# A sparse graph layer with residual and layer norm: two more row tiles left wholly to the end, x scaled sooner, one norm group for the last two pairs, and six residual additions made on TensorE

**Profiler page.** One profiled execution on the slowest core, in us unless ns is written; L12 is line 12 of the kernel. 1 busy time (PEld: TensorE's weight loads), 2 busy tenths in 40 slices (PEclk: granted clock), 3 DMA queues, 4 the chain that ended last, 5 costly groups with the idle time before them and its releaser, 6 DMA issues.

```text
span 284.1 us, 2974 instructions
## 1 busy us (share of the span) xinstructions
PE 166.3 (59%) x684; PEld 126.8 (45%) x684; DVE 242.9 (85%) x538; ACT 200.9 (71%) x280; POOL 119.2 (42%) x166
## 2 busy tenths in 40 slices
PE   1426346065161999634940998767537897797800
PEld 1314234044141788523830886656425473474600
DVE  0698879999999997998899999798789499999970
ACT  2557777887888897989888677769874936244660
POOL 6001101011042850251062777577767777777300
PEclk9999675565757599875995799999968999999775
DMA  7999999999999999999999999999843434747541
GB/s 225 397 422 415 412 421 419 406 422 421 411 414 405 415 397 418 415 408 406 418 419 397 418 403 396 408 401 398 329 122 93 104 102 130 220 124 223 169 155 42
DMA packets 32346, 93.17 MB, mean 328 GB/s; under 512 B 4035, under 2 KB 16966, under 8 KB 32326
## 3 DMA queue, kind: packets, MB, share of 16 engines
q1 hardware_dynamic: 23542, 76.56, 67.5%
q0 software_dynamic: 4608, 12.59, 14.2%
q10 hardware_dynamic: 4176, 3.80, 3.9%
HBM read 84.54 MB, written 8.39 MB: 327 GB/s over the span
## 4 chain that ended last, share of the span: by engine, by line
DMA 33%; DVE 31%; ACT 14%; issue 11%; PE 5%; SPq 2%; ACTq 1%
DMA s_raw<-in_adj_dram 33%; DVE s_found L661 12%; ACT s_junk L352 7%; DVE s_raw L765 4%; DVE s_raw L762 4%; DVE s_stats L767 4%; PE s_bank L450 3%; ACT s_x_all L333 3%; SPq L268 2%; DVE s_stats L790 1%; ACTq L319 1%; DVE s_reach L682 1%; ACT s_acc L313 1%; ACT s_diag L327 1%; DVE s_raw L708 1%
## 5 line engine op out<-in xcount | busy, mean ns | idle before, releaser
L661 DVE FIND_INDEX8 s_found<-s_ones,s_raw 128x8 uint32<-128x1416 f32 (+1 forms) x96 | 150.8, 1581 | 0.0
L352 ACT ACTIVATE s_junk<-s_raw 128x4120 bf16<-128x4120 f32 x31 | 112.8, 3638 | 29.0 <-DMA s_raw<-in_adj_dram 28.8
L599 POOL DMA_INDIRECT s_ring<-rows,s_lane_idx x94 | 93.6, 996 | 29.8 <-issue 22.3
L450 PE MATMUL s_bank<-s_weights,s_x_cols 128*128 128x256 f32 x128 | 50.6, 564 | 67.6 <-ACT s_x_cols L306 47.1
L450 PEld LDWEIGHTS s_bank<-s_weights,s_x_cols 128*128 128x128 f32 x128 | 35.0, 286 | 77.6 <-issue 65.9
L607 POOL TENSOR_SCALAR s_deg<-s_sums 128x2 f32<-128x2 f32 x15 | 3.3, 220 | 111.3 <-ACT s_junk L352 111.2
L489 PE MATMUL s_bank<-s_acc,s_ident 128*128 128x256 f32 (+1 forms) x122 | 45.1, 453 | 4.2 <-ACT s_acc L370 4.2
L503 PE MATMUL s_bank<-s_ring,s_raw 128*128 128x256 f32 x92 | 25.7, 396 | 9.7 <-DMA s_ring<-rows,s_lane_idx 7.6
L503 PE MATMUL s_bank<-s_ring,s_spread 128*128 128x256 f32 x96 | 28.6, 387 | 0.0
L489 PEld LDWEIGHTS s_bank<-s_acc,s_ident 128*128 128x128 f32 x122 | 23.1, 197 | 7.7 <-ACT s_acc L370 4.7
L503 PEld LDWEIGHTS s_bank<-s_ring,s_raw 128*128 128x128 f32 x92 | 16.2, 192 | 22.6 <-issue 11.8
(11 more groups left out here) (84 smaller groups left out, 176.0 us busy)
## 6 DMA issues: line engine op xcount, KB each, us to landing
s_raw<-in_adj_dram SPq DMA_DIRECT2D x64, 704.0 KB, 11.7
s_raw<-in_adj_dram SPq DMA_DIRECT2D x32, 640.0 KB, 9.2
s_x_all<-in_x_dram SPq DMA_DIRECT2D x8, 512.0 KB, 12.6
out_dram<-s_raw SPq DMA_DIRECT2D x15, 256.0 KB, 3.2
rows<-s_acc ACTq DMA_DIRECT2D x29, 128.0 KB, 7.2
s_ring<-rows,s_lane_idx POOLq DMA_INDIRECT x94, 5.7
rows<-s_acc SPq DMA_DIRECT2D x3, 128.0 KB, 2.4
s_weights<-in_L_gnn_weightr_dram SPq DMA_DIRECT2D x1, 256.0 KB, 8.4
```

Source lines behind the costliest of these rows:

```text
L352: nc.scalar.activation(junk[:, :], raw[:, t % RAW, :], ACT.Abs, accum_out=sums[:, t:t + 1]).then_inc(sum_ok, 1)
L450: i = nc.tensor.matmul(h_banks[m % 2][:, v * C:(v + 1) * C], x_cols[:, m % 2, v * KC + k, :], weights[:, side, k, :], start=(k == 0), stop ...
L599: nc.gpsimd.indirect_dma_start(rows, None, tables[s], bass.IndirectOffsetOnAxis(ap=lane_idx[:, R * NS + s:R * NS + s + 1], axis=0)).then_i ...
L661: return nc.vector.max_index(found[:, t // BATCH % 2, t % BATCH, s, :], ones[:, 0:K], seg_cols(t, s, K))
```

**Timings so far.**

| | us |
|---|---|
| median of 3 runs (lowest to highest) | 285.54 (285.22 to 285.97) |
| the profiled execution, its own time | 285.56 |
| its span in the profile | 284.1 |
| busy: VectorE / ScalarE / TensorE / GpSimd | 242.9 / 200.9 / 166.3 / 119.2 |
| VectorE busy between 225 and 270 us (9 stretches of 5 us) | 4.62 to 4.76 in each |
| the last adj transfer ends | 206.6 |

**Computes.**

```python
A = adj + jnp.eye(N, dtype=adj.dtype)
deg = A.sum(axis=1)
dinv = jnp.where(deg > 0, jax.lax.rsqrt(deg), 0.0)
A = A * dinv[:, None] * dinv[None, :]
R = x[:SIZE_U] @ weightr
D = x[SIZE_U:] @ weightd
h = jnp.concatenate([R, D], axis=0)
out = A @ h + bias
out = jax.nn.leaky_relu(out, negative_slope=0.01)
x = _layernorm(x + out, axis=-1)
```

**Patch.**

- FULL_FROM goes from 24 to 22: tiles 22 and 23 get no visit, and their three segments come in the end stage. Their pair (11) takes the place of pair 12 in the first norm group, and pairs 12 and 13 come sooner. The two tile steps before the last carry eleven gathers of end-stage tiles, where seven were; the list of gathers after the stream (LATE) has 41 entries in both kernels. No visit is then left for the time after the stream, so ScalarE's copy of the last visits (line 370), which stood ahead of its diagonals and its scaling of x (line 333), is gone from there.
- Eight spread matrices of tiles 22 to 25 are built during the stream, into the constant buffer.
- END_GROUPS has five groups in place of six; pairs 14 and 15 are one group. VectorE normalizes both halves of the last pair, where ScalarE did one.
- For six pairs (BY_PE, by their place in the end order) ScalarE writes 0.99 * relu(y) in place of y; then TensorE adds 100 * x to y in PSUM, and VectorE makes 0.01 * (y + 100 x) + 0.99 relu(y) in one operation, in place of two.

```diff
-DIAGS = 12
+DIAGS = 11
-FULL_FROM = 24
+FULL_FROM = 22
-END_GROUPS = ((0, 1, 2, 12), (3, 4, 5, 6), (7, 8, 9, 13), (10, 11), (14,), (15,))
+END_GROUPS = ((0, 1, 2, 11), (12, 3, 4, 5), (13, 6, 7, 8), (9, 10), (14, 15))
-S_FIRST = 36
+S_MORE = 8
+BY_PE = (5, 6, 7, 10, 11, 12)
...
-    ahead = [(R, s) for R in range(FULL_FROM, FULL_FROM + BATCH) for s in range(NS - 1)]
-    order[TILES - 3] = ahead[:AHEAD] + order[TILES - 3]
-    order[TILES - 2] = ahead[AHEAD:-1]
+    ahead = [(R, s) for R in range(FULL_FROM, TILES - BATCH) for s in range(NS - 1)]
+    assert not order[TILES - 3]
+    order[TILES - 3], order[TILES - 2] = ahead[:AHEAD + CAP], ahead[AHEAD + CAP:-1]
...
+    more = [(FULL_FROM + n // 2, n % 2) for n in range(S_MORE)]
+    built = sorted([(R, s) for R, segs in stage_segs[:N_EARLY] for s in segs] + more)
...
             sp.wait_ge(half_ok, 1)
             sp.dma_start(out_v[ENDS[-1] // 2][:, 0, :], z_pair(PAIRS - 1, 0, 1)).then_inc(last_st, 16)
-            sp.wait_ge(y_ok, PAIRS)
+            sp.wait_ge(half_ok, 2)
             sp.dma_start(out_v[ENDS[-1] // 2][:, 1, :], z_pair(PAIRS - 1, 1, 1)).then_inc(last_st, 16)
...
-                nc.scalar.copy(z_pair(k), y_pair(k)).then_inc(u_ok, 1)
+                if k in BY_PE:
+                    nc.scalar.activation(z_pair(k), y_pair(k), ACT.Relu, scale=1.0 - SLOPE).then_inc(u_ok, 1)
+                else:
+                    nc.scalar.copy(z_pair(k), y_pair(k)).then_inc(u_ok, 1)
...
+            def residual(k):
+                R = ENDS[2 * k]
+                pe.wait_ge(xs_ok, R + 2)
+                nc.tensor.matmul(y_pair(k), ident_x[:, :], x_all[:, R:R + 2, :].rearrange("p t n -> p (t n)"),
+                                 start=False, stop=True, skip_group_check=True).then_inc(x_ps, 1)
...
-                for _ in visits_of(t - 2 if t < TILES - 1 else TILES - 3 if t == TILES + 1 else TILES):
+                for _ in visits_of(t - 2):
...
+                if k in BY_PE:
+                    pe.wait_ge(u_ok, k + 1)
+                    residual(k)
...
+            nc.vector.tensor_scalar(ident_x[:, :], ident[:, :], 1.0 / SLOPE, None, ALU.mult).then_inc(ident_ok, 1)
...
+                if k in BY_PE:
+                    n = BY_PE.index(k)
+                    dve.wait_ge(x_ps, n + 1)
+                    nc.vector.scalar_tensor_tensor(zk, y_pair(k), SLOPE, zk, ALU.mult, ALU.add).then_inc(z_ok, 1)
+                    dve.wait_ge(z_ok, n + 1)
...
-            nc.vector.tensor_scalar(z_pair(k, 0, 1), z_pair(k, 0, 1), stat(k, 18), stat(k, 20),
-                                    ALU.mult, ALU.add).then_inc(half_ok, 1)
+            for v in range(2):
+                nc.vector.tensor_scalar(z_pair(k, v, 1), z_pair(k, v, 1), stat(k, 18 + v), stat(k, 20 + v),
+                                        ALU.mult, ALU.add).then_inc(half_ok, 1)
```

More of the change, by code:

```diff
@@ L101, in sparse_path @@
     last_stages = [N_EARLY + n for n, R in enumerate(ENDS) if R in LAST_ROWS]
-    built = sorted((R, s) for R, segs in stage_segs[:N_EARLY] for s in segs)
+    more = [(FULL_FROM + n // 2, n % 2) for n in range(S_MORE)]
+    built = sorted([(R, s) for R, segs in stage_segs[:N_EARLY] for s in segs] + more)
     S_EARLY = len(built)
-    built += [(stage_segs[k][0], s) for k in [*end_stages, *last_stages] for s in stage_segs[k][1]]
+    built += [(stage_segs[k][0], s) for k in [*end_stages, *last_stages] for s in stage_segs[k][1]
+              if (stage_segs[k][0], s) not in more]
     built_at = {g: n for n, g in enumerate(built)}
@@ L125, in sparse_path @@
     ident = sb("ident", [P, P])
+    ident_x = sb("ident_x", [P, P])
     ones = sb("ones", [P, P])
@@ L181, in sparse_path @@
     stored = [sem(f"stored{k}") for k in range(Z_PAIRS)]
+    ident_ok, x_ps, z_ok = sem("ident_ok"), sem("x_ps"), sem("z_ok")
     half_ok, last_st = sem("half_ok"), sem("last_st")
@@ L394, in normal @@
                 act.wait_ge(shift_ok, group_of[k] + 1)
-                for v in range(k // (PAIRS - 1), 2):
+                for v in range(2):
                     i = nc.scalar.activation(z_pair(k, v, 1), z_pair(k, v, 1),
@@ L422, in _ @@
                         turned += 1
-            for k in range(turned, PAIRS):
+            for k in range(turned, PAIRS - 1):
                 while rooted <= group_of[k]:
@@ L479, in own_rows @@
                     else:
-                        pe.wait_ge(u_ok, (at - Y_BUFS - N_EARLY) // 2 + 1)
+                        used = (at - Y_BUFS - N_EARLY) // 2
+                        if used in BY_PE:
+                            pe.wait_ge(z_ok, BY_PE.index(used) + 1)
+                        else:
+                            pe.wait_ge(u_ok, used + 1)
                 if k == 0:
@@ L511, in _ @@
             pe.wait_ge(consts, N_CONSTS)
+            pe.wait_ge(ident_ok, 1)
             turn_x(0)
@@ L741, in _ @@
                 build(stage_segs[k][0])
-            assert n_built == S_EARLY + S_FIRST
             def check_lists():
@@ L760, in sums_of @@
                 zk = z_pair(k)
[L761 to L765, removed]
+                if k in BY_PE:
[3 more added lines that the diff above has]
+                    dve.wait_ge(z_ok, n + 1)
+                else:
+                    dve.wait_ge(u_ok, k + 1)
+                    then(nc.vector.scalar_tensor_tensor(zk, zk, SLOPE, zk, ALU.mult, ALU.max))
+                    R = ENDS[2 * k]
+                    dve.wait_ge(xs_ok, R + 2)
+                    then(nc.vector.tensor_tensor(zk, x_all[:, R:R + 2, :].rearrange("p t n -> p (t n)"), zk, ALU.add))
                 for v in range(2):
```

**After the run.** Run time stayed within half a per cent, up by 0.38%.

The changed kernel took 286.50 us (median of 20 runs, 285.11 to 288.50) and the kernel before 285.61 us (20 runs, 284.48 to 286.78). The ratio is 1.0038, with a 95% interval of 1.0022 to 1.0055: slower by about 1 us, where 2.3 us less was forecast. The profiled execution took 285.11 us, the least of the twenty, with a span of 283.6 us, so its trace shows where the work lies, but not the whole of the loss.

What follows compares the result with a forecast made beforehand. The prediction took VectorE's work to set the end until the last gather bounds it. Gains of 1.2 us and 1.0 us from an earlier store burst sum to 2.2 us, giving 283.3 us, range 281.8 to 284.9.

Steps and rivals of the forecast that it cites:

- GpSimd's gathers: End stage: 40 gathers issued steadily from 213.35 to 264.80 us, about 1.3 us each, their end staying near 266 us.
- The tail from VectorE's last half to the last store: Kernel's end: sums 1.4 us, aggregate, variance and root 0.8, shift 1.0, normalizing 1.1, issues 1.0; last store at about 276.0.
- the way to a slower time: TensorE, with six more matmuls and round trips, falls behind and holds the gathers' ring: 287.5 us; slower given 0.06.
- the 4.4 us: Start of the end stage: VectorE's wait for ScalarE's first copy mostly goes, since x is scaled about 5 us sooner.
- the 4.1 us: End stage: six residual additions of 0.69 us each are removed from VectorE.
- the 1 us: End stage: one shift of five small operations is removed from VectorE, about 1 us.
- some 9 us: VectorE's removed wait, residual additions and shift taken alone; a quarter of it was expected as gain.
- the last gather: End of the gathers: feeds TensorE at 269.59 us; about 1.1 us are free before the gathers bound the end.
- 1.2 us: First term of the 2.2 us gain; the last store goes at about 276.0 us, where it went at 277.16.
- a burst of stores: Beside the last gather: stores come some 10 us sooner, giving back about 1 us of its 3.6 us to TensorE.

**Why the prediction was wrong.**

The forecast was 283.3 us, within 281.8 to 284.9, and 86% for faster. The kernel took 286.50 us, against 285.61 before: ratio 1.0038 (1.0022 to 1.0055), on the other side.

**The main cause.** In the end stage VectorE's work still sets the end, and it got new pauses in place of the work that it lost. It waited 4.4 us there before; it waits 10.4 us in the changed kernel's fastest profiled execution and 12.0 us in one of 287.13 us. From the start of VectorE's last search over adj to the last store the fastest execution took 71.07 us, and 70.48 before. The parts add up to that: VectorE began its end stage 1.9 us sooner, the six residuals took 4.4 us from it (six operations with their gaps, 0.73 us each), the tail behind its last half is 0.2 us shorter, and the pauses behind the first pair are 7.1 us, where there were none: +0.6 us. The pauses have two sources, and each takes back about what its part of the change gave.

- *Two heavy pairs one behind the other.* Tiles 22 and 23 now have all six of their gathers added in the end stage, which made pair 11 heavy (4.3 us of TensorE, against 2.5 us of VectorE for a pair), and pair 12, heavy too, was put next to it, right at the start, where TensorE has no lead. VectorE stood 1.55 and 1.48 us there. The kernel with the residuals back on VectorE took 286.18 us, 0.4 us over the one before; with the heavy pairs set apart as well (pair 12 from the fifth place to the eighth, pair 13 from the ninth to the twelfth) it took 284.53 us, with 1.7 us less of pauses, 1.48 us of them the pause at pair 12. That order alone is worth 1.4 to 1.65 us.
- *The residual's round trip.* A residual on TensorE must wait for ScalarE's relu copy, which stands in order behind the wait for VectorE's shift and two normalizations (254.23 us, with its input complete at about 252). TensorE waits 2.3 us for it, VectorE then for TensorE: 2.9 us in three places, 4.5 us in the slower execution. Later pairs come late too, so that VectorE's pauses are 3.6 us more than with the residuals back on VectorE (10.4 against 6.8), and 5.2 us more in the slower execution, against 4.4 us saved. Put into the kernel before alone, the residuals on TensorE made it 2.7 us slower (288.52 us). The matmuls themselves are free: six of the same shape without the wait changed 286.18 to 286.23 us. Taking the waiting one out (287.00 us) or issuing all one pair later (286.05 us) only moved the wait.

**What was right.** GpSimd's gathers kept their pace: 50.9 us for the same 40, 51.45 before. The tail from VectorE's last half to the last store was counted at 5.3 us and took 5.14 (5.38 before). That six round trips could make TensorE fall behind and stop the gathers was named as the way to a slower time, at 287.5 us; it was given 6%, and is near what happened, except that the gathers were not held. In the changed kernel GpSimd itself was never stopped; in the kernel before with the residual alone it was, for 7.0 us.

**The step that failed.** The prediction took the 4.4 us, the 4.1 us and the 1 us as removed from VectorE ("Taken alone that is some 9 us"), and let only the last gather bound them, so that 1.2 us were left, and 1 us from a burst of stores that would come sooner. It put new waits of VectorE for TensorE at nothing: between the gathers and VectorE it assumed room. They are 7.1 us. In fact TensorE's lead over VectorE was part of what kept VectorE without a pause: before, VectorE began 3.1 us after TensorE had finished the first pair (224.07 against 220.97 us), and this lead hid the heavy pairs. With VectorE starting 1.9 us sooner and TensorE no sooner, 0.7 us of it were left (221.65 against 220.94 us), and each pair that TensorE brought late was a pause.

- *The 4.4 us.* 3.3 us are left of them. ScalarE had x scaled 5 us sooner, as forecast (217.64 against 223.57 us, 0.56 of it the stream's), but the first pair's rows were not there: TensorE's first matmul on gathered rows began at 218.47 us, and at 219.01 us before, the same when the 0.56 us of the stream are set off. Only about 1.9 us could be had, not 4.4: 1.1 us from the shorter wait, and 0.8 us because four spread matrices fewer were left to build ahead of it (29 against 33), which the prediction did not count.
- *The shift.* The five operations that fell away were put at about 1 us. Pair 14's normalization now stands behind the joint shift, so that only 0.2 us came of it at the end.
- *The last gather.* It was to be what TensorE waits for. In the changed kernel TensorE had all six gathers of the last pair in hand and ended at 271.05 us, and at 272.76 us in the execution of 287.13 us.
- *The burst of stores.* It did not come 10 us sooner: ScalarE's normalization of the third norm group, which releases it, began at 264.16 us, and at 264.29 us before. With the residuals back on VectorE the last gather did reach TensorE faster, 1.9 us after its issue ended (266.51 to 268.42 us) where it took 3.6 us before, probably since the first store of that burst was issued at 266.91 us, behind the gather, and at 265.41 us before, ahead of the gather's end. It gained nothing, as VectorE took up the last half only at 273.21 us.
- *The spread of the times.* The changed kernel's thirty times lie in two halves, 285.11 to 286.23 us (middle one 285.80, like the kernel before) and 286.78 to 288.50 us, so the median's loss is the upper half. In the changed kernel and two near variants, the three traces in which the long wait for ScalarE was followed by a granted clock near half are of executions of 286.13 to 287.13 us; the two traces in which it was not (one of the changed kernel, one with the residuals a pair later) are of 285.11 and 285.88 us. That the clock makes the upper half is likely by this, but not shown: no run held the clock up while it kept the wait, and the trace of 286.13 us is of the fastest of its kernel's five executions.

Whether the two parts, mended, would add up (heavy pairs apart, and a residual with no ScalarE in its path) was not tried.

**What to carry to other kernels.**

A wait that goes away at the start of a stage is not a gain of its length: look at what the next engine upstream was doing meanwhile, for it may have been building the lead that hides its uneven pieces. Space heavy pieces so that the light ones between them win that lead back. Work moved to an idle engine is cheap if it only adds busy time, and dear if it needs a round trip through a third engine whose queue holds unrelated waits; before counting the saving, read what stands ahead of the new instruction in that queue.

**What the runs showed of the hardware.**

- TensorE's granted clock fell to 0.50 to 0.60 right behind a wait of 2.3 us in a stretch in which it is otherwise at work without a gap, in some executions and not in others of the same kernel; it cost about 1.6 us there. In the kernel before it fell to 0.50 (263 to 266 us) behind a wait of 1.60 us, and cost nothing that shows, since VectorE had work without a gap. Six matmuls that brought it to 1.00 at 216 us did not keep it up through the next waits: 0.50 from 222 to 224 us.
- GpSimd issues an indirect gather of 128 rows every 1.25 us, 0.95 us of it busy and 0.30 us of issue, and some are busy for up to 1.4 us. The pace is the same while VectorE stands (218.08 to 221.84 us, three gathers) and while it works (249.65 to 253.42 us, three gathers).
